# Last layer norm of the node tiles and of the last edge pass, computed with nodes on the partitions

**Profile.** One profiled execution on the slowest core, in us unless ns is written; L12 is line 12 of the kernel. 1 busy time (PEld: TensorE's weight loads), 2 busy tenths in 40 slices (PEclk: granted clock), 3 DMA queues, 4 the chain that ended last, 5 costly groups with the idle time before them and its releaser, 6 DMA issues.

```text
span 5671.0 us, 55660 instructions
## 1 busy us (share of the span) xinstructions
PE 4345.6 (77%) x11277; PEld 1902.0 (34%) x11277; DVE 3604.2 (64%) x5457; ACT 2793.6 (49%) x4071; POOL 2530.1 (45%) x2763
## 2 busy tenths in 40 slices
PE   3998898987767677777878889877777878777554
PEld 1333343333323232323333333333333333333221
DVE  2656565666676767666868667566565666656553
ACT  1666666665555555554445555533344444442111
POOL 4542333207765555107737456333304232127776
PEclk8999999998988888888999999988888989898666
DMA  2111111111212121214425435233212232212220
GB/s 38 51 56 45 51 49 51 45 50 48 73 46 69 46 69 46 59 34 136 142 87 146 123 111 165 78 81 83 76 54 74 65 87 60 73 51 72 59 60 26
DMA packets 533070, 401.82 MB, mean 71 GB/s; under 512 B 359965, under 2 KB 362564, under 8 KB 532845
## 3 DMA queue, kind: packets, MB, share of 16 engines
q1 hardware_dynamic: 453620, 334.36, 19.3%
q0 software_dynamic: 76800, 64.99, 5.7%
q10 hardware_dynamic: 2444, 0.54, 0.0%
HBM read 229.96 MB, written 170.78 MB: 71 GB/s over the span
## 4 chain that ended last, share of the span: by engine, by line
PE 53%; DVE 20%; issue 12%; POOL 6%; ACT 6%; SPq 1%; DVEq 0%; DMA 0%; ACTq 0%; POOLq 0%
PE PA L441 23%; PE PB L432 14%; PE PB L441 7%; PE PA L465 4%; POOL out L1494 3%; POOL rows L1481 3%; DVE DN L966 2%; DVE AG L966 2%; PE PB L426 2%; DVE EF L966 2%; DVE R L905 2%; DVE Z L879 2%; ACT R L661 2%; DVE Z L886 1%; DVE X L879 1%
## 5 line engine op out<-in xcount | busy, mean ns | idle before, releaser
L432 PE MATMUL PB<-R,mean_block 128*128 128x512 f32 x2022 | 1064.3, 642 | 145.1 <-ACT R L659 127.0
L1429 POOL DMA_INDIRECT rows<-table,gi x1000 | 976.8, 977 | 382.6 <-issue 280.5
L659 ACT ACTIVATE R<-PA,bcent 128x512 f32<-128x512 f32 x1011 | 685.7, 687 | 923.9 <-PE PA L441 918.2
L879 DVE SCALAR_TENSOR_TENSOR X<-PA,bcent,R 128x512 f32<-128x512 f32 x567 | 418.8, 749 | 779.8 <-ACT R L661 764.7
L661 ACT ACTIVATE R<-PB,eps 128x512 f32<-128x512 f32 x1011 | 694.9, 687 | 393.7 <-PE PB L432 393.7
L441 PE MATMUL PA<-Y,wcentred 128*128 128x512 f32 x938 | 532.7, 668 | 259.6 <-DVE Y L897 183.0
L1429 POOL DMA_INDIRECT rows<-in_x,gi x600 | 611.7, 1020 | 213.5 <-issue 171.4
L432 PEld LDWEIGHTS PB<-R,mean_block 128*128 128x128 f32 x2022 | 340.6, 197 | 841.3 <-issue 613.7
L1381 POOL COPY gi<-src_slot 128x8 int32 (+1 forms) x125 | 31.1, 249 | 1196.1 <-PE PA L418 604.2
L879 DVE SCALAR_TENSOR_TENSOR Z<-PA,bcent,R 128x512 f32<-128x512 f32 x444 | 331.3, 746 | 299.2 <-ACT R L661 297.6
L905 DVE SCALAR_TENSOR_TENSOR R<-PA,bias,R 128x512 f32<-128x512 f32 x296 | 218.3, 749 | 435.7 <-PE PA L465 302.9
(11 more groups left out here) (206 smaller groups left out, 7291.9 us busy)
## 6 DMA issues: line engine op xcount, KB each, us to landing
table<-rows_o SPq DMA_DIRECT2D x150, 256.0 KB
table<-rows_o SPq DMA_DIRECT2D x300, 128.0 KB
X<-state SPq DMA_DIRECT2D x125, 256.0 KB
SAME<-same_d SPq DMA_DIRECT2D x125, 256.0 KB
DEG<-inv_degree_d SPq DMA_DIRECT2D x100, 256.0 KB
rows<-in_x SPq DMA_DIRECT2D x98, 256.0 KB, 3.1
out<-rows_o SPq DMA_DIRECT2D x98, 256.0 KB, 2.5
state<-X SPq DMA_DIRECT2D x75, 256.0 KB
```

Of the source, the lines that this page charges most:

```text
L432: mm(PB[b][:, :], mean_block[:, :], R[b][:, :], start=True, stop=True)\
L659: lambda b: fn(R[b][:, :], PA[b][:, :], ACT.Square, bias=bcent[:, c:c + 1]))
L879: v.scalar_tensor_tensor(dst[b][:, :], PA[b][:, :], bcent[:, c:c + 1], R[b][:, :], ALU.add, ALU.mult)\
L1429: g.indirect_dma_start(to[b][:, c * D:c * D + D], None, from_, column_of(gi[b], 8 * k + j))\
```

**Starting point.**

- time, median of 3: 5674.42 us
- profiled execution, time / span: 5672.83 us / 5671.0 us
- TensorE busy, matmul / weight load: 4345.6 (77%) / 1902.0 us
- VectorE busy: 3604.2 us (64%)
- ScalarE busy: 2793.6 us (49%)
- GpSimd busy: 2530.1 us (45%)
- mean granted TensorE clock: 0.894
- chain that ended last: PE 53%, DVE 20%, issue 12%, POOL 6%, ACT 6%

**Task.**

```python
x = _layernorm(x + gat(x, edge_attr_16, src[:20000], ...))      # norms 0; 20000 edges have attributes
x = _layernorm(x + sage(x, src, dst, ...))                      # norms 1, 2, 3 inside, norm 4 after
x = _layernorm(x + gru_messages(x, edge_attr_4, src, dst, ...)) # norm 5
x = _layernorm(x + aggregated / maximum(degree, 1) + (x @ Wn + bn))   # norm 6

def _layernorm(x, eps=1e-5):
    return (x - mean(x)) / sqrt(var(x) + eps)
```

**Modification.** For norm 6 alone, in the node stream and in d6, the state is the stationary operand and the weights are the moving one, so that the product lands with 128 nodes on the partitions and 4 x 2 x 64 features on the columns (four products a tile and pair of operands). VectorE adds the bias as a row (broadcast), ScalarE squares, VectorE sums each group of 64 columns to 8 values a partition, ScalarE takes the reciprocal root of 128x8, and VectorE multiplies into the output rows. The product with the block of 1/64, the four transposes and the ScalarE copy of this norm are gone. Node tiles are now turned in through PB and not PA. In d6 the wait for the earlier scatter moves from ScalarE to VectorE.

```diff
+            def row_product(ph, t, bs, order, pairs, waits):
+                for b in bs:
+                    for w in waits:
+                        wait(pe, ph, w, t, b)
+                    for q in range(Q):
+                        for k, (st, w) in enumerate(pairs):
+                            tokens = st[b][:, q * P:(q + 1) * P] if order == "any" else st[b][:, q::Q]
+                            last = mm(PA[b][:, q * P:(q + 1) * P], tokens, w, start=(k == 0), stop=(k == len(pairs) - 1))
+                    last.then_inc(sem_of(ph, "row_product"), per(ph))
...
-                    turn_in(ph, t, b, rows, PA, order, "turned_in")
+                    turn_in(ph, t, b, rows, PB if is_nodes(ph) else PA, order, "turned_in")
...
                 if is_nodes(ph):
-                    norm_of(ph, t, bs, 6, [(wc["wn"], X)], ["normed5"])
-                    turn_out(ph, t, bs, X, order, 7, "normed6")
+                    row_product(ph, t, bs, order, [(X, wc["wn"])], ["normed5"])
...
-                norm_of("d6", t, bs, 6, [(wc["wn"], Y), (centre[:, :], AG)], ["mean"])
-                yield
-                turn_out("d6", t, bs, X, "edge", 7, "normed6")
+                row_product("d6", t, bs, "edge", [(Y, wc["wn"]), (AG, centre[:, :])], ["mean"])
+                yield
+                wait(pe, "d6", "row_centred", t, bs[-1])
...
+            def row_norm(ph, t, bs):                       # ScalarE
+                need_tables(RSQRT)
+                per_tile(ph, t, bs, "row_squared", ["row_centred"], lambda b: fn(R[b][:, :], Z[b][:, :], ACT.Square))
+                per_tile(ph, t, bs, "row_rstd", ["row_variance"],
+                         lambda b: fn(V[b][:, :], V[b][:, :], ACT.Abs_reciprocal_sqrt, scale=1.0 / D, bias=eps[:, :]))
...
                 if is_nodes(ph):
-                    norm_of(ph, t, bs, 6)
-                    rows_out(ph, t, bs, 7, 0)
+                    row_norm(ph, t, bs)
...
+            def row_norm(ph, t, bs, bias_id, rows_free):   # VectorE
+                row = brow[:, bias_id:bias_id + 1, :].to_broadcast([P, Q, P])
+                for b in bs:
+                    wait(dve, ph, "row_product", t, b)
+                    v.tensor_tensor(Z[b][:, :].rearrange("p (q f) -> p q f", q=Q),
+                                    PA[b][:, :].rearrange("p (q f) -> p q f", q=Q), row, ALU.add)\
+                        .then_inc(sem_of(ph, "row_centred"), per(ph))
+                for b in bs:
+                    wait(dve, ph, "row_squared", t, b)
+                    v.tensor_reduce(V[b][:, :], R[b][:, :].rearrange("p (g f) -> p g f", f=D), AX.X, ALU.add)\
+                        .then_inc(sem_of(ph, "row_variance"), per(ph))
+                for b in bs:
+                    rows_free(b)
+                    wait(dve, ph, "row_rstd", t, b)
+                    each = V[b][:, :].rearrange("p (g o) -> p g o", o=1).to_broadcast([P, Q * H, D])
+                    v.tensor_tensor(rows_o[b][:, :].rearrange("p (g f) -> p g f", f=D),
+                                    Z[b][:, :].rearrange("p (g f) -> p g f", f=D), each, ALU.mult)\
+                        .then_inc(sem_of(ph, "row_normed"), per(ph))
...
                 if is_nodes(ph):
-                    norm_of(ph, t, bs, 6, X)
+                    row_norm(ph, t, bs, 0, lambda b: wait_stored(dve, ph, t, b, 0))
...
-                norm_of("d6", t, bs, 6, X, "6d")
-                yield
-                yield
-            each_step(dve, "d6", d6)
+                def rows_free(b):
+                    if not (isinstance(t, int) and t == 0):
+                        dve.wait_ge(scattered[b], t * (4 * 8))
+                row_norm("d6", t, bs, 1, rows_free)
+                yield
+                yield
+            each_step(dve, "d6", d6, peel=True)
```

More of the change, by code:

```diff
@@ L27 @@
 ACT = mybir.ActivationFunctionType
+AX = mybir.AxisListType
 P = 128
@@ L56, in build @@
                                          "diff", "scaled", "hidden")]
+    by_row = ["row_product", "row_centred", "row_squared", "row_variance", "row_rstd", "row_normed"]
     save = lambda l: [f"turned_out{l}", f"rows_out{l}"]
@@ L74, in build @@
         ("d6", TE, ["turned_in", "src_in", "turned_edge", "edge_in", "next", "ends", "end_state", "end_degree",
-                    "hidden_mm", "hidden_relu0", "hidden_relu1", "message", "mean"] + norm(6) + save(7)),
+                    "hidden_mm", "hidden_relu0", "hidden_relu1", "message", "mean"] + by_row),
     ]
@@ L87, in build @@
         n += (TE - 1) // (fours * B) * batches + 1
-        PHASES.append((node_ph, M * (n - node_batch[node_ph]), chain + norm(6) + save(7)))
+        PHASES.append((node_ph, M * (n - node_batch[node_ph]), chain + by_row))
     assert n * M == TM
@@ L207, in build @@
         eps = sb("eps", [P, 1])
+        brow_raw, brow = sb("brow_raw", [P, 2, P]), sb("brow", [P, 2, P])
+        V = [sb(f"V{b}", [P, Q * H]) for b in range(B + M)]
         cols = ["bias0", "bl0", "bl1", "bl2", "bfc", "zero", "bn", "b3", "g0", "g1", "g2", "be0", "be1", "be2",
@@ L412, in _ @@
             pe.wait_ge(prep_dve, 2)
+            for i in range(2):
+                last = mm(PB[1][:, i * P:(i + 1) * P], brow_raw[:, i, :], ident[:, :], start=True, stop=True)
+            last.then_inc(prep_pe, 1)
+            pe.wait_ge(prep_dve, 3)
+            def row_product(ph, t, bs, order, pairs, waits):
[7 more added lines that the diff above has]
+                    last.then_inc(sem_of(ph, "row_product"), per(ph))
             def turn_in(ph, t, b, src, bank, order, stage):
@@ L511, in _ @@
             each_step(pe, "src", lambda t, bs: chain("src", t, bs, "any", True), nodes_of("src"))
-            level = {"d0": 1, "d4": 5, "d5": 6, "d6": 7}
+            level = {"d0": 1, "d4": 5, "d5": 6}
             def pb_free(ph, t, b):
@@ L613, in d6 @@
                     wait(pe, "d6", "edge_in", t, b)
-                    pb_free("d6", t, b)
                     for h, bank in enumerate((PA, PB)):
@@ L675, in rows_out @@
                     wait(act, ph, f"turned_out{level}", t, b)
-                    if ph == "d6":
-                        if not (isinstance(t, int) and t == 0):
-                            act.wait_ge(scattered[b], t * (4 * 8))
                     wait_stored(act, ph, t, b, k)
@@ L685, in _ @@
                 nc.scalar.dma_start(to, from_).then_inc(weights_in, 16)
-            act.wait_ge(prep_dve, 3)
+            act.wait_ge(prep_dve, 4)
             def chain(ph, t, bs, saving):
@@ L691, in out_of @@
                         rows_out(ph, t, bs, level, level - 1)
-                per_tile(ph, t, bs, "x_in", ["turned_in"], lambda b: fn(X[b][:, :], PA[b][:, :], ACT.Copy))
+                bank = PB if is_nodes(ph) else PA
+                per_tile(ph, t, bs, "x_in", ["turned_in"], lambda b: fn(X[b][:, :], bank[b][:, :], ACT.Copy))
                 if not is_nodes(ph):
@@ L802, in d6 @@
                 yield
-                norm_of("d6", t, bs, 6, "6d")
+                row_norm("d6", t, bs)
                 yield
-                rows_out("d6", t, bs, 7, 0)
                 yield
-            each_step(act, "d6", d6, peel=True, fresh=fresh)
+            each_step(act, "d6", d6, fresh=fresh)
         @block.vector
@@ L846, in _ @@
             v.tensor_copy(wcentred[:, 8, :], PB[2][:, 0:P])
-            v.tensor_copy(bcent[:, :], PB[2][:, P:P + NC]).then_inc(prep_dve, 1)
+            v.tensor_copy(bcent[:, :], PB[2][:, P:P + NC]).then_inc(id_steps, 1)
+            dve.wait_ge(id_steps, 4)
+            for i in range(2):
+                c = norm_bias[(6, "6d")[i]]
+                last = v.tensor_scalar(brow_raw[:, i, :], ones[:, 0:P], bcent[:, c:c + 1], None, ALU.mult)
+            last.then_inc(prep_dve, 1)
+            dve.wait_ge(prep_pe, 3)
+            v.tensor_copy(brow[:, :, :], PB[1][:, 0:2 * P].rearrange("p (i f) -> p i f", i=2)).then_inc(prep_dve, 1)
             for b in range(2):
@@ L1203, in store_nodes @@
                     b = B + m
-                    wait(sp, ph, "rows_out7", at, b)
+                    wait(sp, ph, "row_normed", at, b)
                     settle(sp)
@@ L1301, in _ @@
             wait_phase(sp, "src", "turned_out6")
-            sp.wait_ge(prep_dve, 3)
+            sp.wait_ge(prep_dve, 4)
             each_step_of_sp("d0", load_d0, store_d0, lambda: None, "src")
@@ L1343, in load_d6 @@
                     n = reverse(t, b)
-                    wait_before(sp, "d6", "turned_out7", t, b)
+                    wait_before(sp, "d6", "mean", t, b)
                     settle(sp)
@@ L1489, in last_scatter @@
                 gp.wait_ge(staged, n)
-                wait(gp, "d6", "rows_out7", t, b)
+                wait(gp, "d6", "row_normed", t, b)
                 settle(gp)
```

**Effect.** The edit saved 1.8% of the run time.

The changed kernel takes 5568.52 us (median of 4 runs, 5564.25 to 5571.05) where the kernel before took 5670.88 us on the same chip: 102 us less, ratio 0.9819, 95% interval 0.9802 to 0.9836. The profiled execution has a span of 5565.5 us.

What follows compares the result with a forecast made beforehand. The prediction took the fixed order of rounds, with TensorE waiting for the norm, to bind node batches: 49 batches at 2.7 us, about 130 us, and nothing in the last pass, giving 5540 us, between 5475 and 5615 us.

Steps and rivals of the forecast that it cites:

- TensorE's wait in the fixed order of rounds: End of a node batch's last round: TensorE waits for the reciprocal root (0.70 us) and VectorE (0.76 us); the change removes this.
- TensorE then is free about 3.7 us earlier: Last round of a node batch: second product (1.97 us), turn-out (about 1.3 us) and wait go; new products cost 2.6 against 1.96 us.
- 2.7 us a batch: Node batches: the next batch's start moves up by about 2.7 us, about 130 us over 49 batches.
- ScalarE free after 4.4 to 5 us: Last norm of a node batch: ScalarE is free 4.4 to 5 us after the round begins; copies ended at about 7 us before.
- The forecast's own bounds: Node batch's last round: ScalarE free after about 4.4 to 5 us, where the copies ended at about 7 us.
- The forecast's chain: New norm: first tile's product 1.3, two adds 1.4, two sums 1.4, second small root 0.3 us, leaving ScalarE free.
- Up to 4 us where TensorE is full: Node batches in passes where TensorE is full: the change may give up to 4 us.
- 1.2 us where VectorE's scans are on the path: Node batches in passes with VectorE's scans on the path: the change may give 1.2 us.
- The new products: Last norm on TensorE: eight weight loads a tile for two, about 1.3 us a tile, 2.6 us a batch against 1.96 us.
- The way to the other side: VectorE, with 2.7 us a batch more, sets the time beside the edge scans without any gain: 5805 us; chance of slower 0.06.
- The three passes: VectorE in the new norm: three passes a tile for one, 0.69 us each, 2.1 us against 0.76 us.
- The last pass: Last edge pass: paced by GpSimd's gathers and scatters, 410 of 571 us busy, so given no gain.

**Why the prediction was right.**

**The main cause.** The change gains 102 us (5670.88 to 5568.52 us) because TensorE's queue no longer waits for the last norm of a node batch: the transposes that needed the finished norm are gone, and the next batch's turn-in (the transposes of its input rows) runs while VectorE and ScalarE finish. With TensorE made to wait for the finished norm again, and all else of the change kept, the kernel took 5688.89 us, above the 5670.88 us from before the change. That kernel still turns the node tiles in through PB, so the other bank alone gives nothing; whether the gain needs it was not tried. The forecast said that TensorE's wait in the fixed order of rounds binds and that the change removes it; this was right.

**The work taken away is not the cause.** TensorE is 167 us less busy, but with 92 us of products put back behind the new ones, without a wait, the kernel took 5561.41 us against 5568.52 us. In the src round traced, TensorE had 2.46 us of idle time in which to do them. The work of the turn-out transposes was not put back; with TensorE held, all of the saved work stayed away, and nothing was gained. The forecast put both, the second product's 1.97 us and the wait, into "TensorE then is free about 3.7 us earlier", but then took the gain from the moment at which ScalarE gets free, which was the right end to take it from.

**The term that was off: 2.7 us a batch.** Measured were 2.27 us a batch over the 48 intervals between the node batches' stores (109.1 us); 49 times that is 111 us, where the forecast had 130. In a src round the next batch's input is copied 4.56 us after the round's first product, as the forecast said (ScalarE free after 4.4 to 5 us); before the change it was 971.46 - 964.62 = 6.84 us (about 7 forecast). The difference is 2.28 us, though src as a whole kept only 1.9 us a batch of it. The forecast's own bounds give 2.0 to 2.6 us, and the 2.7 us that it multiplied lay above them: this is the term that was mis-sized. That the 4.4 us fitted is in part luck. The forecast's chain to it has two sums of VectorE and no square of ScalarE; in the d2 round traced the second sum waits for the second square (0.63 us), and only one sum (0.69 us) lies on the path. The square left out and the sum too many nearly cancel.

**By passes** (src, d0 and so on to d6 are the edge passes that run one after the other; the node batches run beside all but d6). "Up to 4 us where TensorE is full" came out in one of the two fullest passes: d3, where TensorE was busy for 88% of the time before, gained 3.6 us a batch, but src, with 89%, gained 22.4 / 12 = 1.9 us. In src ScalarE's queue, with the next batch's copy behind the two small roots, took over: without these roots the kernel took 5527.59 us, and by the times of the passes all of the gain came in src and d0. Why d3 kept so much was not tested. "1.2 us where VectorE's scans are on the path" named the right limit and a somewhat small gain: d2, d4 and d5 gained 1.5 to 1.6 us a batch, d1 2.7 us. In the d2 round traced, VectorE's scan starts 5.83 us after the round's first product in place of 7.27 us, 1.44 us earlier, while ScalarE's copy starts 2.99 us earlier; that d2 gained 1.5 us a batch fits VectorE and not ScalarE. The 2.27 us a batch is thus an average over passes with different limits, and that the forecast of one figure for all 49 batches came so near it is in part luck.

**The new products.** They were forecast at 2.6 us a batch and took 1.95 us, like the old ones, in spite of four times as many weight loads. Nothing hung on it.

**The way to the other side,** that VectorE with its added 2.7 us a batch sets the time and the kernel gets slower, was a real limit but not a loss. Doubling VectorE's last pass, 1.38 us a batch, cost 36 us, all of it in d1 to d5; in src and d0 it cost nothing. The three passes came at 0.69 us each, as forecast.

**The last pass** was given nothing and gained nothing (578.5 us before, 580.3 us after), with GpSimd busy for 420 of these 580 us; that GpSimd paces it was not tested. The wait for the earlier scatter moved from ScalarE (67.1 us of its idle time before) to VectorE (57.1 us).

**What stays open.** Why the kernel with TensorE held ends 17 us above the one before the change was not taken apart. The profiles put 16.5 us of it into d1 to d5, where VectorE holds; VectorE's added passes and TensorE's slower clock (mean 0.878 against 0.894) are both candidates. Nor was it shown why 1.38 us of added VectorE work cost 1.8 us a batch in d1 to d5. The excess is largest in d5 (17.3 us for 7 batches), where TensorE's mean granted clock was 0.88 with the added work and 0.91 without. The times by pass are from one profile each, and between the changed kernel and the one with the product put back, whose totals are alike, single passes differ by up to 4.7 us; the gains by pass are no surer than that.

**What to carry to other kernels.**

When every engine runs a fixed order of work for two streams, ask at the end of each round which engine stands waiting for a result only to move it, and take that move off its queue: the time is in the wait, and the busy time saved may be worth nothing. Then forecast the gain from the queue that gets free last, not from the engine that was freed; here ScalarE in some passes and VectorE in others took over after about 2 us, on average. An engine with idle time after the change takes extra work for free, and adding such work is a quick way to show that it no longer binds.

**What the runs showed of the hardware.**

A short wait can bring TensorE to its lower clock, and need not. In the kernel in which TensorE had to wait for the finished norm, the granted clock fell from 1.00 to 0.50 within 3.79 us of idle time, and four products that take 1.96 us at 1.00 took 3.65 us. The changed kernel pays some of this too: in a round of d0 TensorE idles 2.46 us, and the next four products take 3.22 us at a mean granted clock of 0.59, where in src the same idle time leaves the clock at 1.00 and they take 1.96 us. In the d2 round shown further up it idles 1.88 us, and the four products behind take 3.43 us (mean granted clock 0.56 from 2967.40 to 2971.00 us). In the rounds of src, d0 and d2 TensorE had done its products and then transposes before it idled; what decides whether the clock falls was not shown. The rows are the busy time by stretch of the changed kernel: window; length; busy us and count of TensorE's matmuls, its weight loads, VectorE, ScalarE, GpSimd; granted TensorE clock; DMA share; GB/s. The first two are from src, the others from d0.

```profile
956.60:959.10 2.50, 0.04 (x1) 0.03 (x1) 2.29 (x4) 1.85 (x5) 1.89 (x3) 1.00 0.13 24
959.10:961.10 2.00, 1.96 (x4) 0.65 (x5) 0.20 (x1) 1.03 (x2) 1.70 (x2) 1.00 0.74 258
...
1780.40:1782.80 2.40, 0.00 (x0) 0.00 (x0) 2.19 (x4) 1.81 (x5) 1.82 (x2) 1.00 0.74 150
1782.80:1786.00 3.20, 3.17 (x5) 1.36 (x6) 0.23 (x1) 1.06 (x2) 2.31 (x3) 0.59 0.75 209
```

The four products of the d0 round, from the timeline:

```profile
1782.83 3.22 PE L460 MATMUL PA<-X,centre 128*128 128x512 f32 x4 [2.46 <-ACT X L713]
```

The Trainium skill, page "TensorE: Matmul & The Clock Gate", section "What's actually happening", says that the engine's clock has two states, 1.2 and 2.4 GHz, and that idling brings it to the lower. The trace agrees on the levels, with granted clocks of 1.00 and 0.50, and on the fall in idle time where it shows one; the src round shows an idle time without a fall.
